# Routed experts: one row of positions over all experts in place of one sequence for each expert

## What was changed

All experts of a stage form one row of positions j, 64 or 128 of them, written out without hardware loops. At position j TensorE does the first products of tile j and then the last products of tile j - LAG, which may belong to the expert before. The other engines follow the same row. The rounded and low hidden parts have 4 slots each in place of 3; from expert 4 on GpSimd takes the low parts of odd tiles, which VectorE took before; the order of GpSimd's accumulations is a sorted list; the gelu shape turns over four PSUM banks in place of three; the load of weights and the split of weights for a ninth expert are left out.

```diff
     FT, LAG = sh.tiles, {"gated": 3, "gelu": 4}[sh.kind]
-    U = NC * FT
+    U, LATE = NC * FT, 2
...
-    gate_act = lambda k: at(m.tmp1, k % 3)
-    SLOTS_H, SLOTS_P = 4, 3
-    hidden = lambda k: at(m.tmp2, k % SLOTS_H)
+    gate_act = lambda j: at(m.tmp1, j % SLOTS)
+    SLOTS = 4
+    hidden = lambda j: at(m.tmp2, j % SLOTS)
...
-    hidden_part = lambda i, k: m.parts[:, 3 * i + k % SLOTS_P, :]
+    hidden_part = lambda i, j: m.parts[:, SLOTS * i + j % SLOTS, :]
...
-    lg_bank, comb_bank = m.psum[:, 1 if gelu else 5, 0:128], m.psum[:, 3 if gelu else 4, 0:128]
+    lg_bank, comb_bank = m.psum[:, 5, 0:128], m.psum[:, 4, 0:128]
+
+
+    pairs = lambda j: 2 if j < LATE * U else 3
+    g_bank = lambda j: m.psum[:, j % 4 if gelu else 2 * (j % U % pairs(j)), :]
+    u_bank = lambda j: m.psum[:, 2 * (j % U % pairs(j)) + 1, :]
+    ahead = lambda j: j - (4 if gelu else 2 if pairs(j) == 2 or j % U < 2 else 3)
+
+
+    by_pool = lambda j: j % 2 == 1 and not LATE <= j // U < 2 * LATE
+    rests_before = lambda j, pool: sum(by_pool(i) == pool for i in range(j))
+
+
+    ACC_ORDER = sorted([(U * (e + LATE) + FT * c, e, c) for e in range(LATE) for c in range(NC)]
+                       + [(U * e + FT * c + FT + LAG, e, c) for e in range(LATE, NE) for c in range(NC)])
+    acc_count = lambda e, c: [(a, b) for _, a, b in ACC_ORDER].index((e, c)) + 1
 
 
     LOGITS_AT = {4: (0, 1), 6: (2, 3)} if gelu else {2: (0, 1), 3: (2, 3)}
     COPY_AT = 8 if gelu else 4
-    CHOOSE_AT = tuple((0, k) for k in ((9, 10, 11, 12, 16) if gelu else (5, 6, 7, 8, 9))) + ((1, 2), (1, 3))
-    EXPS_AT = ((0, 14), (1, 1)) if gelu else ((1, 1),)
-    TURN_AT = (1, 6) if gelu else (1, 5)
-    COMB_AT = (1, 7) if gelu else (1, 6)
+    CHOOSE_AT = (9, 10, 11, 12, 16, 19, 20) if gelu else (5, 6, 7, 8, 9, 11, 12)
+    EXPS_AT = (14, 18) if gelu else (10,)
+    TURN_AT = 23 if gelu else 14
+    COMB_AT = 24 if gelu else 15
...
-        def wait_hidden(eng, e, k, opening):
-
-            if opening:
-                eng.wait_ge((s["hidden_split"], s["hidden_split_pool"])[k % 2], U // 2 * e + k // 2 + 1)
-            else:
-                eng.wait_ge(s["hidden_split"], U * e - U + k + 1)
+        def wait_hidden(eng, j):
+            eng.wait_ge(s["hidden_split_pool" if by_pool(j) else "hidden_split"], rests_before(j, by_pool(j)) + 1)
...
-            def expert(e, slot, opening):
-                pairs = 2 if opening and not gelu else 3
-                g_bank, u_bank = (lambda k: m.psum[:, 2 * (k % pairs), :]), (lambda k: m.psum[:, 2 * (k % pairs) + 1, :])
-                pe.wait_ge(s["w_split"], e + 1)
-                for k in range(U + LAG):
-                    if opening and slot == 0:
-                        for c in LOGITS_AT.get(k, ()):
-                            logits(c)
-                    if opening and (slot, k) == TURN_AT:
-                        pe.wait_ge(s["comb"], 1)
-                        nc.tensor.transpose(comb_bank, comb, m.ident[:]).then_inc(s["comb_t"], 1)
-                    c, f = k // FT, k % FT
-                    if k < U:
-                        if k >= pairs:
-                            pe.wait_ge(s["h_done"], U * e + k - pairs + 1)
-                        if opening and slot == 0 and f == 0:
-                            pe.wait_ge(s["h_split"], c + 1)
-                        last = product(g_bank(k), slot, "g", f, lambda i: h_part(i, c), True, True)
-                        if not gelu:
-                            last = product(u_bank(k), slot, "u", f, lambda i: h_part(i, c), True, True)
-                        last.then_inc(s["gu_ps"], 1)
-                    k -= LAG
-                    if k >= 0:
-                        c, f = k // FT, k % FT
-                        if f == 0 and opening and slot == 0 and c < 2:
-                            pe.wait_ge(s["log_ready"], 2)
-                        elif f == 0:
-                            pe.wait_ge(s["y_done"], NC * e + c - 1)
-                        wait_hidden(pe, e, k, opening)
-                        last = product(y_bank(c), slot, "d", f, lambda i: hidden_part(i, k), f == 0, f == FT - 1)
-                        last.then_inc(s["y_mm"], 1)
+            def first_products(j):
+                e, k = divmod(j, U)
+                c, f = k // FT, k % FT
+                if k == 0:
+                    pe.wait_ge(s["w_split"], e + 1)
+                if ahead(j) >= 0:
+                    pe.wait_ge(s["h_done"], ahead(j) + 1)
+                if not gelu and j == LATE * U + 2:
+                    pe.wait_ge(s["comb_copied"], 1)
+                if e == 0 and f == 0:
+                    pe.wait_ge(s["h_split"], c + 1)
+                last = product(g_bank(j), e % 2, "g", f, lambda i: h_part(i, c), True, True)
+                if not gelu:
+                    last = product(u_bank(j), e % 2, "u", f, lambda i: h_part(i, c), True, True)
+                last.then_inc(s["gu_ps"], 1)
+
+            def last_products(j):
+                e, k = divmod(j, U)
+                c, f = k // FT, k % FT
+                if f == 0 and NC * e + c < 2:
+                    pe.wait_ge(s["log_ready"], 2)
+                elif f == 0:
+                    pe.wait_ge(s["y_done"], NC * e + c - 1)
+                wait_hidden(pe, j)
+                product(y_bank(c), e % 2, "d", f, lambda i: hidden_part(i, j), f == 0, f == FT - 1)\
+                    .then_inc(s["y_mm"], 1)
...
-            with pe.Fori(1, NE // 2) as r:
-                for slot in range(2):
-                    expert(2 * r + slot, slot, False)
+            for j in range(NE * U + LAG):
+                for c in LOGITS_AT.get(j, ()):
+                    logits(c)
+                if j == TURN_AT:
+                    pe.wait_ge(s["comb"], 1)
+                    nc.tensor.transpose(comb_bank, comb, m.ident[:]).then_inc(s["comb_t"], 1)
+                if j < NE * U:
+                    first_products(j)
+                if j >= LAG:
+                    last_products(j - LAG)
...
+            def round_hidden(j):
+                act.wait_ge(s["h_done"], j + 1)
+                if j >= SLOTS:
+                    act.wait_ge(s["y_mm"], j - SLOTS + 1)
+                nc.scalar.copy(hidden_part(0, j), hidden(j)).then_inc(s["hidden_rounded"], 1)
...
+            for j in range(NE * U):
+                e, k = divmod(j, U)
+                activate(j)
+                if j:
+                    round_hidden(j - 1)
+                if k == U // 2 and e + 1 < NE:
+                    round_weights(e + 1)
...
+            def multiply(j):
+                dve.wait_ge(s["act_done"], j + 1)
+                if j >= SLOTS:
+                    wait_hidden(dve, j - SLOTS)
+                tt(hidden(j), gate_act(j), u_bank(j), ALU.mult).then_inc(s["h_done"], 1)
+
+            def rest_of_hidden(j):
+                dve.wait_ge(s["hidden_rounded"], j + 1)
+                tt(hidden_part(1, j), hidden(j), hidden_part(0, j), ALU.subtract).then_inc(s["hidden_split"], 1)
+
+            def take_y(e, c):
                 dve.wait_ge(s["y_mm"], U * e + c * FT + FT)
-                gate = m.gates[:, slot, c * CH:(c + 1) * CH]
-                if not opening:
-                    dve.wait_ge(s["acc_done"], NC * e - 2 * NC + c + 1)
-                    dve.wait_ge(gates_loaded[slot], 16 * r)
-                if gelu and opening:
-                    last = nc.vector.tensor_scalar(part(slot, c), y_bank(c), w(slot, "b2", width=1), None, ALU.add)
+                gate = m.gates[:, e % 2, c * CH:(c + 1) * CH]
+                if e >= LATE:
+                    dve.wait_ge(s["acc_done"], acc_count(e - 2, c))
+                    dve.wait_ge(gates_loaded[e % 2], 16 * (e // 2))
...
+            for j in range(NE * U + LAG):
+                if j < NE * U and not gelu:
+                    multiply(j)
+                if 1 <= j <= NE * U and not by_pool(j - 1):
+                    rest_of_hidden(j - 1)
+                if j < NE * U and j % U == U // 2 + 1 and j // U + 1 < NE:
+                    rest_of_weights(j // U + 1)
+                if j >= LAG and (j - LAG) % FT == FT - 1:
+                    take_y((j - LAG) // U, (j - LAG) % U // FT)
...
-            for e in range(2):
-                for k in range(1, U, 2):
-                    pool.wait_ge(s["hidden_rounded"], U * e + k + 1)
-                    tt(hidden_part(1, k), hidden(k), hidden_part(0, k), ALU.subtract).then_inc(s["hidden_split_pool"], 1)
-
-            def accumulate(e, slot, c):
-                pool.wait_ge(s["acc_done"], NC * e - NC + c + 1)
-                tt(x(c), x(c), part(slot, c), ALU.add).then_inc(s["acc_done"], 1)
-
-            for e in range(2):
-                pool.wait_ge(late_loaded[e], 16)
-                for c in range(NC):
-                    pool.wait_ge(s["y_done"], NC * e + c + 1)
+            def rest_of_hidden(j):
+                pool.wait_ge(s["hidden_rounded"], j + 1)
```

(146 more changed lines are left out.)

## The computation

```python
def _moe(x, wr, wg, wu, wd):
    logits = x @ wr
    probs = jax.nn.softmax(logits, axis=-1)
    topv, topi = jax.lax.top_k(probs, K)
    topv = topv / jnp.sum(topv, axis=-1, keepdims=True)
    comb = jnp.sum(jax.nn.one_hot(topi, E, dtype=x.dtype) * topv[..., None], axis=-2)
    out = jnp.zeros_like(x)
    for e in range(E):
        h = jax.nn.silu(x @ wg[e]) * (x @ wu[e])
        out = out + comb[..., e:e + 1] * (h @ wd[e])
    return out
```

## The kernel as it stood

| what | value |
|---|---|
| median of three runs | 4241.05 us |
| profiled execution, its own time | 4255.51 us |
| span of the profiled execution | 4253.4 us |
| TensorE matmul busy | 3599.8 us (85%) |
| VectorE busy | 2737.4 us (64%) |
| ScalarE busy | 2262.4 us (53%) |
| GpSimd busy | 1920.6 us (45%) |
| L1296 matmuls of first products, 1920 | 500.6 us busy, 12.4 us idle before |
| L1296 matmuls of last products, 1152 | 346.7 us busy, 67.8 us idle before |

### Its profile

How to read it: one execution, slowest core, us unless ns; L and a number is a source line. 1 busy time by engine, 2 the same in 40 slices (tenths; PEclk the granted TensorE clock), 3 DMA queues, 4 the chain that set the end, 5 groups by cost and what they waited for, 6 DMA issues and landing times. The chain is left out here.

```text
span 4253.4 us, 69032 instructions
## 1 busy us (share of the span) xinstructions
PE 3599.8 (85%) x21732; PEld 2255.3 (53%) x21732; DVE 2737.4 (64%) x5593; ACT 2262.4 (53%) x5180; POOL 1920.6 (45%) x1891
## 2 busy tenths in 40 slices
PE   5799987999879998879998667668699688796986
PEld 3466664666656666646666434346577232573332
DVE  3577675777757776757767545467465587475783
ACT  1555544655545655455554434456344367684664
POOL 0688544888428884468854111125132011331111
PEclk7899998999989999989999888889899699897898
DMA  0211021111211111111102100011000000110000
GB/s 20 64 36 39 26 89 52 37 37 29 83 53 36 39 39 58 58 46 36 38 26 89 50 6 3 15 60 71 32 1 1 29 6 8 61 60 23 5 6 15
DMA packets 73059, 157.63 MB, mean 37 GB/s; under 512 B 27280, under 2 KB 28560, under 8 KB 64912
## 3 DMA queue, kind: packets, MB, share of 16 engines
q1 hardware_dynamic: 72720, 153.50, 11.5%
HBM read 92.75 MB, written 1.97 MB: 22 GB/s over the span
## 5 line engine op out<-in xcount | busy, mean ns | idle before, releaser
L481 POOL TENSOR_TENSOR by_head<-by_head,small 128x128 f32<-128x128 f32 (+3 forms) x1024 | 782.0, 793 | 148.6 <-DVE small L510 147.6
L438 ACT ACTIVATE by_head<-psum,small 128x128 f32<-128x128 f32 (+3 forms) x1024 | 534.8, 532 | 454.1 <-DVE small L506 454.1
L1296 PE MATMUL psum<-h_parts,w_parts 128*128 128x512 f32 x1920 | 500.6, 402 | 12.4 <-DVE h_parts L1555 12.2
L506 DVE TENSOR_REDUCE small<-psum 128x1 f32<-128x128 f32 (+3 forms) x1024 | 429.5, 481 | 80.1 <-PE psum L363 78.1
L1296 PEld LDWEIGHTS psum<-h_parts,w_parts 128*128 128x128 f32 x1920 | 373.0, 195 | 96.9 <-issue 13.5
L1296 PE MATMUL psum<-parts,w_parts 128*128 128x512 f32 x1152 | 346.7, 417 | 67.8 <-DVE parts L1490 62.8
L800 DVE TENSOR_REDUCE tmp<-psum 128x1 f32<-128x512 f32 x512 | 326.7, 682 | 101.6 <-PE psum L663 101.6
L373 PE MATMUL psum<-const,by_head 128*128 128x128 f32 x2560 | 374.5, 275 | 10.0 <-ACT gates L445 7.1
L373 PEld LDWEIGHTS psum<-const,by_head 128*128 128x128 f32 x2560 | 293.6, 141 | 158.5 <-issue 134.4
L746 ACT ACTIVATE by_head<-psum 128x512 f32<-128x512 f32 x512 | 284.8, 601 | 158.9 <-PE psum L673 156.9
L358 PE MATMUL psum<-big,p 64*128 64x128 f32 (+3 forms) x2048 | 350.7, 461 | 4.3 <-ACT by_head L438 2.2
(11 more groups left out here) (307 smaller groups left out, 6978.4 us busy)
## 6 DMA issues: line engine op xcount, KB each, us to landing
tmp<-tmp SPq DMA_DIRECT2D x768, 64.0 KB, 2.0
gates<-gates_by_expert SPq DMA_DIRECT2D x39, 1024.0 KB, 5.6
w<-l0f_experts_dram SPq DMA_DIRECT2D x36, 384.0 KB, 3.0
by_head<-gates_by_expert SPq DMA_DIRECT2D x10, 1024.0 KB, 5.4
w<-l0f_attn_dram SPq DMA_DIRECT2D x4, 1408.0 KB, 7.3
h<-x SPq DMA_DIRECT2D x20, 256.0 KB, 2.3
w<-l2f_experts_dram SPq DMA_DIRECT2D x9, 514.5 KB, 3.5
w<-l1f_experts_dram SPq DMA_DIRECT2D x9, 448.0 KB, 3.3
```

Source lines behind the costliest of these rows:

```text
L438: nc.scalar.activation(probs(u), s_bank(u), ACT.Exp, bias=neg_max(u), accum_out=row_sum(u))\
L481: nc.gpsimd.tensor_tensor(probs(u), probs(u), row_inv(u).to_broadcast([P, width(u // 2)]), ALU.mult)\
L506: nc.vector.tensor_reduce(neg_max(u), s_bank(u), AX.X, ALU.max, negate=True).then_inc(s["max_done"], 1)
L1296: ins = nc.tensor.matmul(bank, w_part(a, slot, name, f), values(b), start=first and i == 0, stop=last and i == 2)
```

## Forecast, written ahead of the run

The prediction took TensorE's wait and slow matmuls at expert borders as the bound, with GpSimd second in experts 2 and 3. It summed 4241 - 76 (gated stages) - 11 (gelu stage) = 4154, predicting 4155 us, between 4125 and 4190.

## Measured

Change in run time: -1.7%.

The changed kernel takes 4170.64 us (median of four runs, 4157.0 to 4182.31), the kernel before 4241.45 us beside it (four runs). The ratio is 0.9831, 95% interval 0.9802 to 0.9859: 70.8 us or 1.7% faster, and 15.6 us above the predicted 4155. The profiled execution has a span of 4164.0 us where the one before had 4253.4.

What follows compares the result with a forecast made beforehand.

Steps and rivals of the forecast that it cites:

- The main cause: Expert borders: the last three tiles' closing products have nothing beside them during their ScalarE and VectorE chain; at most 24 us a gated stage.
- The terms: Five expert stages: 19 us saved in each of four gated stages, 76 us together, and some 11 us in the gelu stage.
- the slots, the PSUM rotation and the written-out code: Rest of the change: slot count, PSUM rotation and written-out code were said to move nothing large.
- 3.4 us laid to a border: Gated expert's border: 1.61 us idle, then slow matmuls, 2.85 us for six where 1.36 would do; seven borders per stage.
- The 0.91 that the forecast took for the border: Border of a gated expert: granted clock put at 0.91 over a stretch with slow matmuls.
- experts 2 and 3: Gated stages: GpSimd, busy 18.97 of 20 us with postponed gating and adding, as second limit; about 18.5 us an expert.
- moving odd low parts to GpSimd: Gated stages from expert 4 on: relieves VectorE where the border's chain ran late, at a 16.5 us pace.
- The strongest counter-case: Experts from 4 on: in-order GpSimd falls behind, slows VectorE, 20.5 us in place of 19.75; 4253 us; chance of slower 0.04.

## Afterwards

### Why the prediction was right, and which of its steps were not

**Direction and range held.** Forecast were 4155 us in a range of 4125 to 4190; the kernel takes 4170.6 us, down from 4241.4. The main cause is the one named: the last three tiles of an expert no longer drain TensorE alone, because the next expert's first products stand between them. Shown by undoing only that: with every engine but GpSimd ending an expert before the next, and all else of the change kept, the kernel took 4225.0 us on a chip on which two merged kernels (one with all low parts from expert 4 on made by VectorE, one with three slots for the hidden parts) took 4173.8 and 4172.1, and the kernel before 4258.5. So 51 to 53 of 85 to 86 us there are the overlap. In the traces the five expert stages took 858.9 us before, 834.5 with the borders put back and 772.8 merged, so 61.7 of 86.1 us. The idle time ahead of the last products fell from 67.8 to 15.5 us over the kernel.

**The terms.** 76 us were forecast for the gated stages and 74.4 came (651.6 to 577.2); 11 for the gelu stage and 11.6 came. The forecast laid nearly all of both to the borders. Of the 74.4 us, 54.4 are the overlap (631.6 with the borders put back), and of the 11.6 us 7.2 (202.9). A tile's pace of 2.04 us through the border is what the trace shows, and experts 5 and 6 take 16.3 us as eight such tiles do.

**Wrong: that the slots, the PSUM rotation and the written-out code move nothing large.** With the borders put back the kernel is still faster than before by 33 us. With VectorE making all low parts besides it is faster by 11 us on its chip, and with three slots for the gate and the hidden parts on top by 31 us on another; by the stage sums of one trace each these three gain 24, 26 and 14 us. The size is open within these numbers. That it is not nothing is shown: the 95% intervals of all three ratios to before lie below 1 (0.9904 to 0.9948, 0.9943 to 0.9995, 0.9913 to 0.9958).

What moved in the experts is the clock. With the borders put back and the division of low parts of before, a border has the same wait (1.63 against 1.61 us), but the six matmuls behind expert 4's wait take 1.62 us, not 2.85, and expert 5 takes 18.3 us, not 19.8, at a granted clock of 1.00 where before had 0.93. Of the 3.4 us laid to a border, some 2 are the drain and the wait (18.3 less 16.3), some 1.3 are matmuls at the lower clock level (1.2 of 2.4 GHz), and 0.2 are neither. (The 0.91 that the forecast took for the border is the clock of the window from 570 to 590 us, in experts 2 and 3; expert 4 with its border had 0.93.) The lower clock does not belong to the loops as such: in the kernel before, expert 6 took 18.5 us at 1.00 in two stages of four, with the same wait. But in the two kernels with loops experts 5 and 6 took 19.2 us or more in 13 of 16 cases, and in the three kernels without loops and with borders never more than 18.3. Four slots in the kernel with loops made nothing (0.9995 of its time, 0.9974 to 1.0017). A smaller piece is expert 7, in which the kernel before splits weights for a ninth expert: 18.7 us before, 18.0 with the borders put back and low parts on VectorE. Which part of what remains does it, and why an equal wait costs the clock at one border and not at the next, stays open. The sum of the forecast came out since it counted the drain and the slow clock under one name. That was luck: had the rest of the change moved nothing, the overlap alone would have given 51 to 62 us and not 87.

**Wrong: that moving odd low parts to GpSimd matters.** The prediction used it for the pace from expert 4 on. With VectorE making them all, the merged kernel took 0.9804 of the time before, the changed one 0.9831, and experts 5 and 6 took 16.4 and 16.3 us.

**Near in size, wrong in cause: experts 2 and 3.** About 18.5 us each were forecast, for GpSimd's postponed gating; 19.4 and 18.5 came. The limit there is the weight load, which the prediction did not have: the overlap moved the end of expert 1 into expert 2, the load for expert 3 hangs on that end, and ScalarE stood 2.47 us for it. VectorE split the late weights in front of TensorE's next products, so that TensorE stood 1.61 us at the start of expert 3 and then had six matmuls in 2.67 us. Behind that, with GpSimd and VectorE both busy for 19.05 of 20 us, TensorE kept its 2.04 us a tile. With the load freed, and GpSimd's work the same, experts 2 and 3 took 16.9 and 17.5 us, so that the deduction came near by luck. GpSimd is a limit all the same, but later: expert 4 then took 22.9 us (21.5 to 21.7 in the other stages), TensorE waiting 3.19 us for a low part behind GpSimd's queue. With the low parts on VectorE as well, experts 2 to 4 took 16.6, 17.3 and 17.3 us and the kernel 0.979 of the time before, in one run.

**The strongest counter-case did not occur, but was real.** It said that GpSimd, in order, would fall behind with low parts that TensorE needs. In the changed kernel the weight wait holds experts 2 and 3 up; GpSimd's first low part for expert 4 is ready 8.7 us after that expert begins, and TensorE does not wait for it. With the weight wait removed it is ready after 13.1 us, and the counter-case occurred in expert 4, at 21.5 to 22.9 us.

**Off by 15.6 us.** The terms do not make this miss: the stages gained 86.0 us, and 87 were forecast. The medians differ by 70.8 us and the two traced executions by 89.8, as that of before, 4255.5 us, lies 14.1 above its median and that of the changed kernel, 4165.7, lies 4.9 below. What lies outside the five stages took 3376 to 3404 us over ten traces, with the same code in all, so a difference of 15 us between a trace and a median is of the size of this scatter.

### What to carry to other kernels

Where a lagged pipeline (last products some tiles behind the first ones) restarts for each block, read the border itself: its wait, and how slowly the matmuls behind it run. Running one index over all blocks removed both here; then check every load and every in-order queue that hung on the end of a block, since that end now lies inside the next block. A wait that seems a cost may also be what lets another queue catch up, so removing it can move the loss instead of ending it.

### What the hardware showed that was not expected

Equal waits can come with different clocks, even within one stage of one kernel: in the kernel before, a border wait of 1.61 us was followed by six matmuls in 2.85 us behind expert 4 and by six in 1.66 us behind expert 6. With the borders merged TensorE ran at a granted clock of 1.00 in experts 5 and 6 of every stage.

VectorE's subtraction of two SBUF tiles takes 0.68 us alone and up to 1.73 us beside a GpSimd operation, while its product with a PSUM tile takes 0.67 to 0.69 us in both cases. At other times the subtraction keeps its 0.68 us and GpSimd pays: two adds, 1.29 us each where nothing holds them up, take 3.42 us (changed kernel, VectorE's and GpSimd's timelines in experts 2 and 3):

```profile
549.57 0.69 DVE L1489 TENSOR_TENSOR tmp<-tmp,psum 128x512 f32<-128x512 f32 x1 [0.75 <-ACT tmp L1392]
550.18 0.68 DVE L1493 TENSOR_TENSOR parts<-tmp,parts 128x512 fp32r<-128x512 f32 x1
554.26 1.73 DVE L1493 TENSOR_TENSOR parts<-tmp,parts 128x512 fp32r<-128x512 f32 x1
570.90 0.67 DVE L1489 TENSOR_TENSOR tmp<-tmp,psum 128x512 f32<-128x512 f32 x1
571.50 0.68 DVE L1493 TENSOR_TENSOR parts<-tmp,parts 128x512 fp32r<-128x512 f32 x1
```

```profile
554.16 1.29 POOL L1580 TENSOR_TENSOR x<-x,tmp 128x512 f32<-128x512 f32 x1
569.91 3.42 POOL L1580 TENSOR_TENSOR x<-x,tmp 128x512 f32<-128x512 f32 x2
```

The Trainium skill, "SBUF — State Buffer", section "Who interferes with whom", says that a VectorE instruction with two SBUF inputs contends with a GpSimd one that reads SBUF; the rows agree. In the gelu stage of the merged kernel an expert took 22.03 us with GpSimd's share of the low parts and 21.76 us without it; that contention is the reason is not shown.

The Trainium skill, "TensorE: Matmul & The Clock Gate", section "Wait — 56ns, not 53.3ns?", gives 215.7 ns from start to start of back-to-back matmuls of 512 columns at the full clock. Here the nine matmuls of a tile, each with a weight load of its own, take 2.04 us at a granted clock of 1.00, 227 ns each; the measured figure is the one to plan with for these products.
